# A graph-attention, linear-attention and mixture-of-experts block: node tiles finished one per step of the walk instead of in groups of seven

### What is the reference?

```python
xn = layernorm(x)                                   # x: 6250 x 256
# graph attention, 4 heads of 64, 100000 edges src -> dst, dst sorted
feat = (xn @ W).reshape(N, 4, 64)
e = leaky_relu(el[src] + er[dst], 0.2)
ex = exp(e - segment_max(e, dst)[dst])
rst = segment_sum(feat[src] * ex / segment_sum(ex, dst)[dst], dst) + bias
gnn = xn + elu(rst)
# linear attention with 8 heads over the same rows
mix = ((phi(q) @ (phi(k).T @ v)) / (phi(q) @ sum(phi(k)))) @ wo + bo     # phi = elu + 1
x2 = x + gnn + mix
# router and 8 experts, 256 -> 1024 -> 256, on layernorm(x2)
top_p, top_idx = top_k(softmax(xt @ Wr + br), 2)
y[e] = gelu((xt_norm * ln_g[e] + ln_b[e]) @ W1[e] + b1[e]) @ W2[e] + b2[e]
out = x2 + sum over the two experts of weight * y[e]
```

### What was edited?

- Reciprocal, scaling, ELU and the adding of the skip rows are done for one tile of 128 x 256 at a time, from step 197 on (n - G - 1 is the tile being scaled, n - G - 3 the one being finished), instead of seven tiles at once. ScalarE's exponential is made by tile too. At the walk's end only tiles 47 and 48 still want ELU and the addition.
- VectorE adds all skip rows; GpSimd adds none. They are loaded in two parts of a group (4 and 3 tiles), and the loads stand in another order among SyncE's transfers. The first skip rows are loaded before the first expert weights, and the separate buffer of the last group is gone.
- Tiles 35 to 37 are turned within the walk as well.
- Behind the walk the two groups' statistics come first, then one pair of square roots for all tiles (before: 35 tiles, then 14), one top-two selection for all 49 tiles and one calculation of the shares. ScalarE does all turns before it normalises rows.

```diff
 GROUPS = T // RG
-STATS = [(0, 5), (5, 7)]
-PICKS = [(0, 35), (35, 49)]
+STATS = [(0, 7)]
+PICKS = [(0, 49)]
...
 WORDS = 64 * 65536
-SCALED, ADDED = 6, 5
+ADDED = 5
+FRONT = 4
 VALUED = (4, 6)
 FINAL = G + RG
+TURNED = J + 2 - (FINAL + 5)
 assert T % RG == 0 and PAIRS * 2 + 1 == T and J % STEPS == 0 and G % RING == 0
 
...
-            def load_mid(g):
-                tiles = RG - 1 if g == GROUPS - 1 else RG
-                sp.dma_start(mid_of(g)[:, 0:tiles, :], nodes(mid_d, g * RG, tiles)).then_inc(mid_read[g % 2], 16)
-                if tiles < RG:
-                    sp.dma_start(mid_of(g)[0:TAIL, tiles:RG, :], nodes(mid_d, T - 1, 1)).then_inc(mid_read[g % 2], 16)
+            def load_mid(g, part):
+                k0, k1 = ((0, FRONT), (FRONT, RG))[part]
+                whole = k1 - 1 if part and g == GROUPS - 1 else k1
+                sp.dma_start(mid_g[:, k0:whole, :], nodes(mid_d, g * RG + k0, whole - k0)).then_inc(mid_read[part], 16)
+                if whole < k1:
+                    sp.dma_start(mid_g[0:TAIL, whole:k1, :], nodes(mid_d, T - 1, 1)).then_inc(mid_read[part], 16)
...
+            def front_added(g):
+                sp.wait_ge(x2_made, g * RG + FRONT)
+                load_mid(g + 1, 0)
+
             def group_added(g):
-                sp.wait_ge(x2_made, g + 1)
-                if g < ADDED:
-                    load_mid(g + 1)
+                sp.wait_ge(x2_made, (g + 1) * RG)
+                if g + 1 < GROUPS:
+                    load_mid(g + 1, 1)
                 store_x2(g)
 
+            sp.wait_ge(mid_out, 16 * RG)
+            load_mid(0, 0)
+            load_mid(0, 1)
+            sp_chunk(PAIRS - 1)
+            sp_chunk(PAIRS)
+            front_added(0)
+            sp_chunk(PAIRS + 1)
             for u in range(2):
                 load_w1(0, u)
-            load_mid(0)
             group_added(0)
+            front_added(1)
             next_w1(1)
+            group_added(1)
             next_w1(2)
-            group_added(1)
+            front_added(2)
             next_w1(3)
             group_added(2)
             next_w1(4)
+            front_added(3)
+            group_added(3)
             next_w1(5)
-            group_added(3)
+            front_added(4)
             next_w1(6)
+            group_added(4)
             for u in range(2):
                 sp.wait_ge(low_ready[u], X - 1)
             sp.dma_start(b2_b, b2.rearrange("(a e) d -> a e d", a=1).to_broadcast([P, X, D])).then_inc(b2_in, 16)
-            group_added(4)
-            sp.wait_ge(msg_ready, J)
-            load_mid(GROUPS - 1)
+            front_added(5)
+            group_added(5)
             sp.wait_ge(acc_done, J)
             load_w2(1)
             load_w2(2)
             load_w2(3)
-            group_added(5)
...
-            def add_mid(g):
-                z = acc[:, g * RG:(g + 1) * RG, 0:D]
-                pool.wait_ge(elu_made, g + 1)
-                pool.wait_ge(x2_made, g)
-                pool.wait_ge(mid_read[g % 2], 16 * (g // 2 + 1) + (16 if g == GROUPS - 1 else 0))
-                pool.tensor_tensor(z, z, mid_of(g)[:, :, :], ALU.add).then_inc(x2_made, 1)
-
-            for g in range(ADDED, GROUPS):
-                add_mid(g)
...
-                g, k = divmod(n - FINAL, RG)
-                if 0 <= g < SCALED and k == 1:
-                    act_exp(g)
+                if 0 <= n - G - 2 < T:
+                    act_exp(n - G - 2)
+                if 0 <= n - FINAL - 6 < TURNED - 1:
+                    act_turn(n - FINAL - 6)
                 if 0 <= n - FINAL - 6 < ADDED * RG:
-                    act_turn(n - FINAL - 6)
                     act_square(n - FINAL - 6)
...
-            t0, t1 = ADDED * RG, (GROUPS - 1) * RG
-            act_turns(t0, t0 + 2)
+            act_exp(T - 1)
+            act_turns(TURNED - 1, TURNED + 1)
             act.activation(weigh[:, 0, :], before[:, :], ACT.Identity, bias=minus1[:, :]).then_inc(tables_made, 1)
             act.copy(weigh[:, 1, :], ones[:, :]).then_inc(tables_made, 1)
-            act_exp(GROUPS - 1)
-            act_std(0)
-            act.wait_ge(elu_made, GROUPS)
+            act.wait_ge(elu_made, T)
             act.copy(iota_two[:, :, :], iota16[:, :].unsqueeze(2).to_broadcast([P, P, 2])).then_inc(tables_made, 1)
             act.copy(value_two[:, :, :], value[:, :].unsqueeze(2).to_broadcast([P, T, 2])).then_inc(tables_made, 1)
-            act_turns(t0 + 2, t1)
-            for t in range(RG):
-                act_norm(t)
-            for t in range(t1, T):
-                act_turn(t)
-                act_norm(RG + t - t1)
-                if t == T - 3:
-                    act_std(1)
-            for t in range(2 * RG, T):
+            act_turns(TURNED + 1, T - 3)
+            act_std(0)
+            act_turns(T - 3, T)
+            for t in range(T):
                 act_norm(t)
...
-            def scale_group(g):
-
-                d = den[:, g * RG:(g + 1) * RG, :]
-                dve.wait_ge(acc_done, G + (g + 1) * RG - 1)
-                dve.reciprocal(d, d).then_inc(den_turn, 1)
-                dve.wait_ge(den_turn, g + 1)
-                z = acc[:, g * RG:(g + 1) * RG, 0:D].rearrange("p t (h d) -> p t h d", h=GH)
-                wide = acc[:, g * RG:(g + 1) * RG, :].rearrange("p t (h c) -> p t h c", c=HC)[:, :, :, 0:GD]
-                dve.scalar_tensor_tensor(z, wide, 1.0, d.unsqueeze(3).to_broadcast([P, RG, GH, GD]), ALU.mult, ALU.mult).then_inc(scaled, 1)
-
-            def elu_group(g):
-                z = acc[:, g * RG:(g + 1) * RG, 0:D]
-                dve.wait_ge(z_exp, g + 1)
-                dve.scalar_tensor_tensor(z, low_g[:, :, :], 1.0, z, ALU.min, ALU.max).then_inc(elu_made, 1)
-
-            def add_group(g):
-                z = acc[:, g * RG:(g + 1) * RG, 0:D]
-                dve.wait_ge(elu_made, g + 1)
-                dve.wait_ge(mid_read[g % 2], 16 * (g // 2 + 1))
-                dve.scalar_tensor_tensor(z, z, 1.0, mid_of(g)[:, :, :], ALU.mult, ALU.add).then_inc(x2_made, 1)
+            def tile_den(t):
+                dve.wait_ge(acc_done, G + t)
+                dve.reciprocal(den[:, t, :], den[:, t, :]).then_inc(den_turn, 1)
+
+            def scale_tile(t):
+
+                z = acc[:, t, 0:D].rearrange("p (h d) -> p h d", h=GH)
+                wide = acc[:, t, :].rearrange("p (h c) -> p h c", c=HC)[:, :, 0:GD]
+                dve.wait_ge(den_turn, t + 1)
+                dve.scalar_tensor_tensor(z, wide, 1.0, den[:, t, :].unsqueeze(2).to_broadcast([P, GH, GD]), ALU.mult, ALU.mult).then_inc(scaled, 1)
+
+            def elu_tile(t):
+                z = acc[:, t, 0:D]
+                dve.wait_ge(z_exp, t + 1)
+                dve.scalar_tensor_tensor(z, low_g[:, t % RG, :], 1.0, z, ALU.min, ALU.max).then_inc(elu_made, 1)
+
+            def add_tile(t):
+                z = acc[:, t, 0:D]
+                part, value_there = mid_there(t)
+                dve.wait_ge(elu_made, t + 1)
+                dve.wait_ge(mid_read[part], value_there)
+                dve.scalar_tensor_tensor(z, z, 1.0, mid_g[:, t % RG, :], ALU.mult, ALU.add).then_inc(x2_made, 1)
...
-                g, k = divmod(n - FINAL, RG)
-                if 0 <= g < SCALED:
-                    if k == 0:
-                        scale_group(g)
-                    if k == 2:
-                        elu_group(g)
-                    if k == 3 and g < ADDED:
-                        add_group(g)
+                first, second = n - G - 1, n - G - 3
+                if 0 <= first < T:
+                    tile_den(first)
+                if 0 <= second < T:
+                    elu_tile(second)
+                if 0 <= first < T:
+                    scale_tile(first)
+                if 0 <= second < T:
+                    add_tile(second)
...
                 dve.wait_ge(logit_done, t1)
-                in_turn(dve, pick_turn, 15 * i,
-                        lambda: dve.tensor_tensor(lg, logits(i)[:, :, 0:X], wide1(root3[:, t0:t1]), ALU.mult),
+                in_turn(dve, pick_turn, 0,
+                        *[(lambda k=k, a=a, b=b: dve.tensor_tensor(rt_l[:, a:b, :], logits(k)[:, :, 0:X],
+                                                                   root3[:, a:b].unsqueeze(2).to_broadcast([P, b - a, X]), ALU.mult))
+                          for k, (a, b) in enumerate(ROUTED)],
                         lambda: dve.tensor_tensor(lg, lg, wide8(br_b[:, :]), ALU.add),
...
                     dve.tensor_tensor(high_hots_of(t0, t1), high_hots_of(t0, t1), valued, ALU.mult).then_inc(high_hots, 1)
 
-            scale_group(GROUPS - 1)
+            for t in (T - 2, T - 1):
+                elu_tile(t)
+                add_tile(t)
             stats_rows(ADDED * RG)
             stats_group(GROUPS - 2)
-            elu_group(GROUPS - 1)
+            stats_group(GROUPS - 1)
             std_groups(0)
             pick(0)
-            stats_group(GROUPS - 1)
-            std_groups(1)
...
```

(66 more changed lines are left out.)

### What does the profiler show before the change?

The page is one execution under the profiler, slowest core; times in us unless marked ns, Lnnn a source line. Parts: engine busy times, 40 slices in busy tenths (PEclk is TensorE's granted clock), DMA queues, the critical chain, the costliest instruction groups (busy, mean ns, idle before and its releaser), DMA issues. The chain is left out here.

```text
span 1851.6 us, 46766 instructions
## 1 busy us (share of the span) xinstructions
PE 1554.4 (84%) x11262; PEld 1285.7 (69%) x11262; DVE 1242.8 (67%) x3528; ACT 1150.4 (62%) x3325; POOL 1218.0 (66%) x1136
## 2 busy tenths in 40 slices
PE   6857777877888888888887777649999999999995
PEld 5635555555656767777775666538888889888984
DVE  6655556656666677777887888787666666656662
ACT  4666666676777777777886898664444444444441
POOL 2067777777777777777777777125676666766663
PEclk8978999999999999999998898659999999999998
DMA  7845566566544555555555665662333332333332
GB/s 214 261 122 142 164 176 169 167 182 172 168 121 129 143 155 158 157 155 148 154 155 172 192 204 187 218 215 37 51 46 53 54 46 45 53 54 48 50 47 24
DMA packets 149159, 241.07 MB, mean 130 GB/s; under 512 B 27537, under 2 KB 114825, under 8 KB 147625
## 3 DMA queue, kind: packets, MB, share of 16 engines
q0 software_dynamic: 61216, 134.00, 31.7%
q1 hardware_dynamic: 85944, 103.25, 17.1%
q10 hardware_dynamic: 1744, 0.85, 0.2%
HBM read 182.39 MB, written 55.62 MB: 129 GB/s over the span
## 5 line engine op out<-in xcount | busy, mean ns | idle before, releaser
L875 POOL DMA_INDIRECT w_s<-table,w_s x784 | 803.2, 1024 | 260.8 <-issue 234.1
L2166 PE MATMUL bank<-w_s 128*128 128x260 f32 x1952 | 521.8, 414 | 136.5 <-DVE w_s L1599 135.9
L2166 PEld LDWEIGHTS bank<-w_s 128*128 128x128 f32 x1952 | 376.9, 201 | 234.1 <-DVE w_s L1599 170.9
L1074 ACT ACTIVATE w_s<-w_s 128x64 f32 x976 | 260.2, 337 | 68.2 <-ACT w_s L1069 68.0
L2383 PE MATMUL bank<-acc,w_s 128*128 128x256 f16 (+1 forms) x2736 | 291.2, 266 | 1.4 <-DVE acc L2011 1.4
L2404 PE MATMUL bank<-w_s,acc 128*128 x2520 | 284.5, 273 | 7.1 <-DVE acc L2025 5.4
L1599 DVE SCALAR_TENSOR_TENSOR w_s<-w_s 128x256 f32<-128x256 f32 x732 | 271.6, 420 | 13.5 <-ACT w_s L1074 8.9
L939 POOL DMA_INDIRECT out<-mid_g,low_g x105 | 177.5, 1691 | 148.6 <-ACT mid_g L1257 81.3
L2383 PEld LDWEIGHTS bank<-acc,w_s 128*128 x2736 | 253.3, 98 | 31.0 <-issue 2.0
L2404 PEld LDWEIGHTS bank<-w_s,acc 128*128 128x128 f16 x2520 | 245.8, 98 | 36.9 <-issue 8.6
L1081 ACT COPY w_s<-bank 128x512 bf16<-128x512 bf16 x244 | 141.3, 579 | 165.8 <-PE bank L2146 161.5
(11 more groups left out here) (326 smaller groups left out, 2157.4 us busy)
## 6 DMA issues: line engine op xcount, KB each, us to landing
stage<-in_L_ffn_W SPq DMA_DIRECT2D x32, 512.0 KB, 4.8
w_s<-table,w_s POOLq DMA_INDIRECT x784
w_s<-in_x SPq DMA_DIRECT2D x48, 256.0 KB, 4.0
w_s<-xT_d SPq DMA_DIRECT2D x96, 128.0 KB
w_park<-low_g SPq DMA_DIRECT2D x18, 512.0 KB, 3.8
w_s<-w_park SPq DMA_DIRECT2D x9, 1024.0 KB, 9.1
table<-w_s SPq DMA_DIRECT2D x24, 264.0 KB, 3.7
xn_d<-acc SPq DMA_DIRECT2D x7, 896.0 KB, 5.0
```

Source lines behind the costliest of these rows:

```text
L875: pool.indirect_dma_start(out=ring[:, u, k, :], out_offset=None, in_=table[:, :], in_offset=bass.IndirectOffsetOnAxis(ap=srcT[:, (q * RING ...
L1074: last = act.activation(m[:, e, 0:GD], rows[:, e, 0:GD], ACT.Copy, scale=m[:, e, GD:HC])
L2166: last = pe.matmul(bank[2 + k.at % 2][:, 0:ROW], hot32[:, k.at % 4, s, :], msg[:, k.at % 2, s, :], start=s == 0, stop=s == SUB - 1)
```

### How fast was the old version?

| | us |
|---|---|
| median of 3 runs | 1855.34 (1849.94 to 1856.02) |
| profiled execution, its own time | 1853.32 |
| span of its profile | 1851.6 |
| busy in the span | TensorE 1554.4, VectorE 1242.8, ScalarE 1150.4, GpSimd 1218.0 |

### What happened to the run time?

Change in run time: -0.56%.

The kernel after the change takes 1843.25 us (median of 11 runs, 1838.93 to 1848.07) against 1855.26 us before, a ratio of 0.9944 with a 95% interval of 0.9932 to 0.9957: 10.4 us faster by the ratio (the medians lie 12.0 us apart). The span of its profile is 1843.9 us.

What follows compares the result with a forecast made beforehand. The prediction took VectorE and ScalarE together to hold the walk's last 50 steps, and VectorE, with ScalarE close beside, the stretch behind. Walk 3 us longer, 10 us off behind it: -7 us, so 1848 us, range 1837 to 1862.

Steps and rivals of the forecast that it cites:

- VectorE gets about 20 us more work in the walk: In the walk: three short operations for some 47 tiles, reciprocals and two formerly waiting groups add about 20 us of VectorE work.
- Much of it goes into VectorE's idle time, and the walk ends 3 us longer: In the walk: much of VectorE's added work should fill its idle time, leaving the walk 3 us longer.
- The 5.4 us wait for the first skip rows goes, and is a gain: In the walk: VectorE's 5.4 us wait for the first skip rows goes, making room for added work.
- The stretched gathers come back to about 1 us: In the walk: gathers stretched beside long VectorE operations, such as one of 2.81 us, should come back to about 1.
- Behind the walk 10 us are saved: Behind the walk: shorter scaling and small product, one merged selection and earlier ranking were taken to save 10 us.
- ScalarE allows less than VectorE's 12 us: Behind the walk: VectorE could rank about 12 us sooner; ScalarE's normalisations and value scaling follow square roots only 4 us sooner.
- The rival: In the walk: no added VectorE work hidden, walk some 15 us longer, kernel about 1861 us; chance of slower 0.21.

### Why was the prediction right, and which of its steps were not?

The time moved the way that was forecast, by 10.4 us by the ratio of 0.9944 where 7 were predicted (measured 1843.25 us, forecast 1848). **The main cause is that the node tiles are finished evenly, one a step, up to the walk's last step.** With the first 35 tiles finished seven at a time again, and all else as changed, 6.3 of the gained 10.4 us were lost (ratio to before 0.9978 instead of 0.9944). With the last seven put back behind the walk, 7.8 us were lost (0.9986; its trace shows 4.2 of them). By the intervals of the ratios the first loss is 3 to 10 us and the second 4 to 11; these are estimates. The two aren't independent, and don't add up to the whole. The traces agree for the walk: counted from the 52nd last sum, the three kernels that finish one tile a step came to the 14th last sum in 159.3 to 160.0 us, and the five that finish seven at a time in 163.4 to 164.0. Three of the five had no wait for skip rows, and one of those three no stretched gathers either, so these two do not make the 4 us.

1. *VectorE gets about 20 us more work in the walk.* Right in kind, too large. In the last 52 steps it is busy 186.2 us instead of 172.1, so 14.1 us more. One tile takes 1.07 us with its reciprocal, since the four operations overlap each other's start; I had reckoned some 0.1 to 0.2 us more a tile.

2. *Much of it goes into VectorE's idle time, and the walk ends 3 us longer.* It ended 2.5 us shorter (207.7 against 210.2 us over the last 52 sums). VectorE's idle time fell from 38.5 to 21.9 us. The term was mis-sized because I counted work and left out its placement: an operation or burst of 2.0 to 2.4 us makes the next step's one-hot matrix late. With the short operations of the first 35 tiles placed in bursts of seven, VectorE was busy as long (186.7 us), but the last 52 sums took 213.5 us, with TensorE's waits for the one-hot matrices at 13.2 us instead of 6.7. Of these 5.8 us, 4.0 were there at the 14th last sum; 1.7 came where the last burst met the first single tiles, which neither kernel has.

3. *The 5.4 us wait for the first skip rows goes, and is a gain.* The wait went, but it was no gain by itself. With only that load moved ahead, the kernel took 1.0001 of the time before (0.9987 to 1.0015): a wait of 5.31 us for a gather appeared ten us later, and a lead of 5.8 us shrank to 0.7 from one sum to the next. At that place the walk was held by GpSimd as well.

4. *The stretched gathers come back to about 1 us.* Right: their mean fell from 1172 to 1041 ns. By itself it brings little: with short operations in bursts the mean was 1064 ns and the ratio still 0.9986. GpSimd had more slack (24.2 us of waits for a free ring slot with the change, 9.0 before). The Trainium skill, "SBUF — State Buffer", section "SBUF: two separate sides", says that VectorE and GpSimd share one pair of ports, taken as a lock for a whole instruction: by VectorE's operations in a two-port mode, and by those with two SBUF inputs against a GpSimd operation that reads SBUF. It says that GpSimd can't write the descriptors of its own DMAs while an operation in a two-port mode locks it out. The traces agree with such a lock for the long operations, which have two SBUF inputs, beside gathers that read their row numbers from SBUF: the gathers' mean is 1170 to 1175 ns in the four kernels with 128x1792 operations and 1041 to 1064 ns in the four with 128x256 ones.

5. *Behind the walk 10 us are saved.* Right, and a little short: 11.7 us (66.0 to 54.3 from the walk's end to the first row gather). The traces, one execution each, split it. The additions' move from GpSimd to VectorE gives 5.0 (7.0 from two held-up operations, less an addition of 2.0); finishing the last tiles in the walk gives 3.6 more (61.0 to 57.4); and the merged statistics and selection 3.1 (57.4 to 54.3). The middle one holds some differences between the kernels' walks as well. The scaling of 5.42 us was GpSimd's addition of 3.95 us, waited out, and then its own 2 us: without that addition it took 2.03. The lock that the Trainium skill's page "SBUF — State Buffer" describes (section "SBUF: two separate sides") would do just that, and the trace agrees. Yet in the kernel before, taking GpSimd's additions away was worth nothing by itself (1.0023): in its trace the walk's end lost the same 5 us.

6. *ScalarE allows less than VectorE's 12 us.* Wrong, by 2 us. VectorE came to ranking 11.4 us sooner and to the placement's result 11.6 us sooner, with no wait ahead of it. ScalarE's 49 normalisations (24.18 us) began 4.5 us sooner, about as reckoned, but with the 14 turns out of the way the value scaling (12.72 us) ended 10.8 us sooner, 2.2 us ahead of VectorE's reading of the placement.

7. *The rival, none of VectorE's added work is hidden and the kernel takes 1861 us.* It didn't happen. Nearest to it came the two forms in which 35 tiles were finished seven at a time: their last 52 sums took 214.3 and 213.5 us, longer than before, and their ratios were still 0.9978 and 0.9986.

### What carries over to other kernels?

Where a pipelined loop has side work on an engine that is four fifths busy, spread it evenly over the steps, even if the small pieces cost more in sum: 14 us more VectorE work made this walk 2.5 us shorter, and nearly the same work in bursts made it 6 us longer than that. Before a wait is counted as a gain, see what the next engine would have reached by then; here the wait for a load of 5.4 us only hid one for a gather of 5.3 us. Work that is batched at the end of a loop costs more behind it than its own length if square roots and logits queue up after it: here 6.4 us of VectorE work on the last tiles in place of 2.7 made the stretch behind the walk 7.5 us longer.

### What was new in the hardware's behaviour?

A gather that GpSimd issued beside one VectorE operation of 128x1792 (2.02 us) was mostly stretched to 1.9 to 2.8 us. Beside three or seven operations of 128x256 back to back (1.09 and 2.43 us) it took 0.94 to 1.21 us, but for one of 2.38. The same VectorE time in shorter pieces left GpSimd nearly undisturbed. The 128x1024 operations (1.22 us) that all these kernels have stretched some gathers too, mostly to between 1.2 and 2.0 us.

The granted TensorE clock held 1.00 (2.4 GHz) for the 4 us behind the walk's end in the kernel after. In the two variants of the kernel before it fell within the last steps, to a mean of 0.74 in the last 4.4 us of one, behind waits of about 1.8 us for messages; a set of eight matmuls that takes 2.02 us at full clock took 2.79 there, and 3.57 in the other. But in the kernel before such a set took 3.29 us at 1152.10, with a granted clock of 0.65 from 1151.5 to 1155.5, behind a wait of only 0.81 us. So these rows do not show that the length of a wait decides it. Stretches of 10 us with a mean of 0.83 also stand within the last 52 steps of the kernel after.
